# Cross-attention: the softmax maxima go into Q's rows by block transpose and DMA instead of TensorE and ScalarE

## The diff under test

The negated maxima are split into two float32r parts instead of three bfloat16 ones; 16 columns of a 128x32 tile hold them. VectorE turns that tile in blocks of 32x32, SyncE stores it to DRAM, and after that store has landed two loads (one per half of the partitions) put the rows into Q's operand. Unit M and its ScalarE copies are gone, the first score of a quad waits for the loads, and the K rows have 51 instead of 52 rows. The finds lead by 20 steps instead of 18. SyncE's order is new: maxima of a quad stand between the loads of Q and K.

```diff
-NEGS = 3
+NEGS = 2
+BLOCK = 32
-LINKS = 5
+LINKS = 4
-LEAD = 18
+LEAD = 20
...
-    + [(SC * q + 10, "M", (q + 1) % QUADS, (q + 1) // QUADS) for q in range(QUADS)]
...
+        neg_scratch = nc.dram_tensor("neg_scratch", (QUADS, BLOCK, P), F32, kind="Internal").ap()
-        neg_rest = sb("neg_rest", [P, QUAD * TC])
-        neg_parts = sb("neg_parts", [P, QUAD * TC, NEGS], BF16)
+        neg_parts = sb("neg_parts", [P, BLOCK], F32R)
+        neg_turned = sb("neg_turned", [P, BLOCK])
...
+            def load_neg(n, q):
+
+                sp.wait_ge(max_turned, QUADS * n + q + 1)
+                wait(sp, neg_in[q], 2 * DMA * n)
+                sp.dma_start(neg_scratch[q].rearrange("r (i t) -> i r t", i=P // BLOCK), neg_turned[:, :])                  .then_inc(neg_stored[q], DMA)
+                sp.wait_ge(neg_stored[q], DMA * (n + 1))
+                rows = neg_scratch[q].rearrange("(p a s) t -> a p (s t)", a=2, s=2 * TC)
+                for par in range(2):
+                    row = TILE * par + NEG_ROW
+                    sp.dma_start(q_rows[row:row + NEGS, n % 2, 2 * q:2 * q + 2, :].bitcast(F32)
+                                   .rearrange("p h t -> p (h t)"), rows[par, 0:NEGS]).then_inc(neg_in[q], DMA)
...
                 if exists(b + 1):
                     load_q(b + 1)
-                    for q in range(QUADS - 1):
-                        load_k(b + 1, q)
+                for q in range(QUADS):
+                    if exists(b) and q < QUADS - 1:
+                        load_neg(b, q + 1)
+                    if exists(b + 1) and q == 1:
+                        load_k(b + 1, 0)
+                        load_k(b + 1, 1)
+                    if exists(b + 1) and q == 2:
+                        load_k(b + 1, 2)
+                if exists(b + 1):
+                    load_neg(b + 1, 0)
...
-                elif kind == "M":
-                    pe.wait_ge(max_parts, QUADS * n + index + 1)
-                    for m in range(2 * TC):
-                        for par in range(2):
-                            first = TILE * par + NEG_ROW
-                            mm = nc.tensor.matmul(side[first:first + NEGS, P * m:P * (m + 1)],
-                                                  neg_parts[:, TC * (2 * (m // TC) + par) + m % TC, :],
-                                                  ident_bf[:, :], start=True, stop=True)
...
                 if c == 0 and half == 0:
-                    pe.wait_ge(taken["M"], QUADS * b + q + 1)
+                    pe.wait_ge(neg_in[q], 2 * DMA * (b + 1))
...
-                elif kind == "M":
-                    act.wait_ge(full["M"], PER["M"] * n + index + 1)
-                    for par in range(2):
-                        rows = slice(TILE * par + NEG_ROW, TILE * par + NEG_ROW + NEGS)
-                        last = nc.scalar.activation(
-                            q_rows[rows, n % 2, 2 * index:2 * index + 2, :].rearrange("p h t -> p (h t)"),
-                            side[rows, :], ACT.Copy)
-                    last.then_inc(taken["M"], 1)
...
-                nc.vector.tensor_reduce(piece_max[:, q % 2, TC * j + c, piece:piece + 1], found[:, at % FOUND_BANKS, 0:width],
+                nc.vector.tensor_reduce(piece_max[:, q % 2, TC * (2 * (j % 2) + j // 2) + c, piece:piece + 1], found[:, at % FOUND_BANKS, 0:width],
...
                 else:
-                    nc.vector.tensor_tensor(neg_parts[:, :, 2], neg_rest[:, :], neg_parts[:, :, 1],
-                                            ALU.subtract).then_inc(max_parts, 1)
+                    if quad > 0:
+                        dve.wait_ge(neg_stored[(quad - 1) % QUADS], DMA * ((quad - 1) // QUADS + 1))
+                    nc.vector.transpose(neg_turned[:, :], neg_parts[:, :].bitcast(F32)).then_inc(max_turned, 1)
```

More of the change, by code:

```diff
@@ L178, in xattn_kernel @@
         ident = sb("ident", [P, P])
-        ident_bf = sb("ident_bf", [P, P], BF16)
         gamma_c = sb("gamma_c", [P, DC])
@@ L217, in xattn_kernel @@
         max_chain = sem("max_chain")
-        max_parts = sem("max_parts")
+        max_turned = sem("max_turned")
+        neg_stored = [sem(f"neg_stored{q}") for q in range(QUADS)]
+        neg_in = [sem(f"neg_in{q}") for q in range(QUADS)]
         inverted = sem("inverted")
@@ L247, in xattn_kernel @@
         ident_ready = sem("ident_ready")
-        ident_bf_ready = sem("ident_bf_ready")
         audio_pad = sem("audio_pad")
@@ L455, in later_setup @@
                 mm.then_inc(full["MT"], 1)
-                pe.wait_ge(ident_bf_ready, 1)
                 pe.wait_ge(dve_ready, 1)
@@ L767, in _ @@
             nc.vector.memset(minus_half[:, :], -0.5)
+            nc.vector.memset(neg_parts[:, :].bitcast(F32), 0.0)
             nc.vector.memset(v_rows[64:P, SC - 1], 0.0)
@@ L771, in _ @@
             dve.wait_ge(ident_ready, 1)
-            nc.vector.tensor_copy(ident_bf[:, :], ident[:, :]).then_inc(ident_bf_ready, 1)
             def search(b, q, n, at):
@@ L790, in split_max @@
                     return
+                dve.wait_ge(max_chain, (LINKS - 1) * quad + link)
+                width = QUAD * TC
                 if link == 1:
[L792 to L795, removed]
+                    nc.vector.tensor_copy(neg_parts[:, 0:width], neg_max[:, :]).then_inc(max_chain, 1)
                 elif link == 2:
[L797 to L800, removed]
-                else:
-                    nc.vector.tensor_tensor(neg_parts[:, :, 2], neg_rest[:, :], neg_parts[:, :, 1],
-                                            ALU.subtract).then_inc(max_parts, 1)
+                    nc.vector.tensor_tensor(neg_parts[:, width:2 * width], neg_max[:, :],
+                                            neg_parts[:, 0:width].bitcast(F32), ALU.subtract).then_inc(max_chain, 1)
+                else:
+                    if quad > 0:
+                        dve.wait_ge(neg_stored[(quad - 1) % QUADS], DMA * ((quad - 1) // QUADS + 1))
+                    nc.vector.transpose(neg_turned[:, :], neg_parts[:, :].bitcast(F32)).then_inc(max_turned, 1)
             def split_weights():
```

## The computation

```python
a = layer_norm(audio_kv, ln_gamma, ln_beta)
Q = (x @ Wq.T).reshape(B, Tt, HEADS, HEAD_DIM).transpose(0, 2, 1, 3)
K = (a @ Wk.T).reshape(B, Ta, HEADS, HEAD_DIM).transpose(0, 2, 1, 3)
V = (a @ Wv.T).reshape(B, Ta, HEADS, HEAD_DIM).transpose(0, 2, 1, 3)
scores = einsum('bhtd,bhsd->bhts', Q, K) * HEAD_DIM ** -0.5
attn = softmax(where(mask, scores, -inf), axis=-1)
out = einsum('bhts,bhsd->bhtd', attn, V).transpose(0, 2, 1, 3).reshape(B, Tt, D)
return x + tanh(gate) * (out @ Wo.T)
```

## Where the time went without the edit

| | before |
|---|---|
| time, median of 3 (lowest, highest) | 949.36 us (937.25, 950.92) |
| profiled execution, its own time | 947.19 us |
| its span | 945.4 us |
| TensorE busy | 896.3 us (95%) |
| VectorE busy | 699.2 us (74%) |
| ScalarE busy | 654.6 us (69%) |
| TensorE idle ahead of its matmuls of the finds, on VectorE | 10.1 us |
| TensorE idle ahead of its matmuls of the scores, on ScalarE | 5.3 us |
| M units: TensorE matmuls, ScalarE copies | 256 of 0.22 us, 64 of 0.59 us |
| chain that ended last: TensorE, VectorE | 76%, 15% |

### Profiler output for the unedited kernel

The page is one execution under the profiler, slowest core; times in us unless marked ns, Lnnn a source line. Parts: engine busy times, 40 slices in busy tenths (PEclk is TensorE's granted clock), DMA queues, the critical chain, the costliest instruction groups (busy, mean ns, idle before and its releaser), DMA issues.

```text
span 945.4 us, 20312 instructions
## 1 busy us (share of the span) xinstructions
PE 896.3 (95%) x7773; PEld 561.0 (59%) x7773; DVE 699.2 (74%) x1709; ACT 654.6 (69%) x1225; POOL 158.1 (17%) x169
## 2 busy tenths in 40 slices
PE   4599999999999999999999999999999999999997
PEld 3465566655656556665666556665566656666554
DVE  7467977688776986779776887867877797767840
ACT  4405787768777695767877696775967778676774
POOL 6500320024001230013100240022300132000000
PEclk9758999999999999999999999997999999999999
DMA  4594307542475406733175424753167430734000
GB/s 150 87 155 98 57 10 108 127 77 57 57 109 117 93 3 93 149 55 78 14 108 122 88 47 63 101 123 71 20 84 151 62 79 6 111 47 76 2 2 12
DMA packets 45409, 72.54 MB, mean 77 GB/s; under 512 B 8808, under 2 KB 39032, under 8 KB 45312
## 3 DMA queue, kind: packets, MB, share of 16 engines
q1 hardware_dynamic: 44624, 71.24, 42.4%
q10 hardware_dynamic: 688, 0.00, 0.0%
HBM read 25.52 MB, written 6.34 MB: 34 GB/s over the span
## 4 chain that ended last, share of the span: by engine, by line
PE 76%; DVE 15%; ACT 5%; issue 3%; DMA 1%; POOL 0%; SPq 0%; ACTq 0%; DVEq 0%; POOLq 0%
PE found L596 20%; PE mixed L613 19%; PE sides L320 16%; PE scores L575 12%; DVE piece_max L779 9%; DVE audio L330 3%; ACT probs L749 2%; PE sides L557 2%; PE sides L509 2%; PE scores L320 2%; PE sides L530 1%; DVE bn L853 1%; ACT q_rows L733 1%; DMA audio<-in_ctx 1%; PE sides L544 1%
## 5 line engine op out<-in xcount | busy, mean ns | idle before, releaser
L779 DVE TENSOR_REDUCE piece_max<-found 128x1 f32<-128x400 f32 (+2 forms) x1024 | 547.1, 566 | 136.2 <-PE found L596 128.3
L749 ACT ACTIVATE probs<-scores 128x512 f32<-128x512 f32 x832 | 454.2, 598 | 141.7 <-PE scores L575 141.0
L596 PE MATMUL found<-k_rows,q_rows 52*128 52x400 f32 (+1 forms) x1024 | 366.3, 403 | 19.1 <-DVE piece_max L779 10.1
L575 PE MATMUL scores<-q_rows,k_rows 52*128 52x256 f32 x1664 | 337.2, 318 | 6.0 <-ACT probs L749 5.3
L596 PEld LDWEIGHTS found<-k_rows,q_rows 52*128 52x128 f32 x1024 | 191.4, 189 | 207.3 <-DVE piece_max L779 127.8
L613 PE MATMUL mixed<-probs,v_rows 128*17 128x256 f32 x3328 | 267.4, 389 | 0.4 <-ACT probs L749 0.4
L575 PEld LDWEIGHTS scores<-q_rows,k_rows 52*128 52x128 f32 x1664 | 221.6, 187 | 32.6 <-ACT probs L749 22.7
L613 PEld LDWEIGHTS mixed<-probs,v_rows 128*17 128x17 f32 x3328 | 59.3, 95 | 70.1 <-issue 34.4
L724 ACT ACTIVATE v_rows<-sides,mask_c 128x256 f32<-128x256 f32 (+1 forms) x96 | 40.8, 472 | 66.0 <-PE sides L320 48.3
L979 POOL COPY v_rows<-mask_c 128x32 f32<-128x32 f32 (+1 forms) x56 | 14.0, 259 | 425.1 <-PE mixed L613 425.0
L819 DVE TENSOR_TENSOR k_parts<-sides,k_parts 128x400 fp32r<-128x400 f32 (+2 forms) x60 | 34.5, 575 | 50.4 <-ACT k_parts L713 50.4
(11 more groups left out here) (100 smaller groups left out, 739.8 us busy)
## 6 DMA issues: line engine op xcount, KB each, us to landing
k_rows<-k_parts SPq DMA_DIRECT2D x384, 100.1 KB
audio<-in_ctx SPq DMA_DIRECT2D x24, 512.0 KB, 5.5
q_rows<-q_scratch SPq DMA_DIRECT2D x48, 128.0 KB, 4.3
q_scratch<-q_parts SPq DMA_DIRECT2D x8, 512.0 KB, 3.0
text<-in_x SPq DMA_DIRECT2D x8, 256.0 KB, 6.7
residual<-in_x SPq DMA_DIRECT2D x8, 256.0 KB, 2.9
out_dram<-result SPq DMA_DIRECT2D x8, 256.0 KB, 2.2
k_rows<-bias_scratch SPq DMA_DIRECT2D x64, 13.0 KB
```

The lines of the kernel that those rows point to most:

```text
L575: mm = nc.tensor.matmul(scores[:, at % SCORE_BANKS, T * j:T * (j + 1)], k_rows[first:first + ALL_ROWS, 2 * q + j, P * c:P * (c + 1)], q_ro ...
L596: nc.tensor.matmul(found[:, at % FOUND_BANKS, 0:hi - lo], q_rows[first:first + ALL_ROWS, b % 2, pair, P * c:P * (c + 1)], k_rows[first:fir ...
L749: nc.scalar.activation(probs[:, k % PROBS, 2 * T * half:2 * T * (half + 1)], scores[:, at % SCORE_BANKS, :], ACT.Exp)\
L779: nc.vector.tensor_reduce(piece_max[:, q % 2, TC * j + c, piece:piece + 1], found[:, at % FOUND_BANKS, 0:width], AX.X, ALU.max).then_inc(f ...
```

## Forecast, written ahead of the run

TensorE, busy 95% of the span, was taken as the bound; 7 x 10 = 70 us lost against 23 us saved gave 47 us slower, about 996 us, taken as 990 us, between 955 and 1025 us.

## Timing with the edit

The edit cost 7.8% of the run time.

| | before | after |
|---|---|---|
| time, median (lowest, highest) | 945.43 us (937.25, 950.92) | 1021.71 us (1009.19, 1021.99) |
| profiled execution's span | 945.4 us | 1020.1 us |
| TensorE busy | 896.3 us (95%) | 924.6 us (91%) |
| ScalarE busy | 654.6 us (69%) | 619.8 us (61%) |
| mean granted clock of TensorE | 0.966 | 0.899 |

The changed kernel is slower: ratio 1.0782, 95% interval 1.0660 to 1.0904. By the medians this is 76 us. The median before is now of four executions, hence 945 us instead of 949.

The account below looks back on a forecast made before the run.

Parts of the forecast that it names:

- Quad 1's stand: At quad 1's first score, TensorE waits about 7 us for maxima queued behind six Q loads, in seven batches.
- The landing of 2.2 us: Time taken for the maxima's store, and again for their two loads, to land after issue, from the small store's landing.
- Quad 3's stand: At quad 3's first score, TensorE waits about 3 us for maxima queued behind two quads' K loads, in seven batches.
- The saving of 23 us from the M units and ScalarE's copies: 32 M units leave TensorE, some 19 us; 64 ScalarE copies go, given 4 us because ScalarE is busy only 69%.
- the others catch up: Other engines catch up while TensorE stands, so the forecast is taken as 990 us instead of about 996 us.

## Afterwards

### Why the prediction was right in direction and short in size

The main cause of the 76 us: quad 1's maxima stand behind the next batch's Q loads in SyncE's program order, so TensorE stands, waiting for the maxima, 6.6 to 7.7 us at quad 1's first score in seven batches, and runs the 15 us behind at a granted clock of 0.51 to 0.71. With the maxima of quad 1 put ahead of the Q loads and nothing else changed the kernel took 943.84 us, 0.9990 (0.9955 to 1.0026) of the kernel before, where the changed kernel takes 1.0782.

- **Quad 1's stand: right in size, in part by luck.** The prediction read from the trace before that the Q loads' issue ends at 328.50 and the score starts at 327.47, and gave about 7 us in seven batches, 49 us. The trace after has 48.7 us. Inside it errors cancel: the store took 4.1 to 5.3 us from its issue to the loads' (2.6 were taken), the two loads 1.84 us from their issue to the score (3.2 were taken), and in one batch after the Q loads end 0.03 us behind the score's due time (356.62 against 356.59) instead of 1 us. The landing of 2.2 us, taken as a small store's, was that of the result's store, of 256 KB; the maxima's store has 16 KB.
- **Quad 3's stand: right in place, four times too large as a wait, and near in sum by luck.** 3 us in each of seven batches, 21 us, were forecast; five waits of 0.2 to 1.5 us came, 5.5 us in all. In one batch after, the maxima's store was issued at 416.35, behind the K loads, and its loads at 418.75, after 2.4 us; store and loads together took about 4 us of the 5.8 that the prediction took; and quad 3's first score in the trace before starts at 383.55, not at 382.96, where a K load is issued. What the prediction left out is the clock behind these waits: from quad 3's first score to the next batch's first score the four batches with a wait of 1.1 to 1.5 us took 32.1 to 32.2 us, the other three 28.5, so some 15 us more were lost. With quad 1's maxima moved ahead of the Q loads and quad 3's ahead of the second K load, and no wait there, all seven took 28.4 to 28.5 us.
- **The saving of 23 us from the M units and ScalarE's copies: near in the batches, too large for the whole.** In that same kernel with both quads' maxima moved, a batch without a fall of the clock takes 106.9 us from its first score to the next batch's (409.89 to 516.75), where the kernel before takes 109.3 (412.27 to 521.56): some 2.4 us less, about 20 us in eight. But the first score of all comes 4.4 us later, at 85.95 us instead of 81.56, a term that the prediction did not have, and the kernel as a whole is 1.5% (0.8 to 2.3%) faster than before, some 14 us. That run holds the other parts of the change too, the lead of 20 among them, so it does not measure the saving alone.
- **The missing term: the clock. This is the step that failed.** The prediction's sum counted a stand as the time that TensorE waits, and then took 6 us off because the others catch up. What follows a stand is dearer, not cheaper: the granted clock of the 15 us behind the seven stands is 0.59 on average, where the kernel before has 1.00, and 661 matmuls run in these seven times 15 us. With 54 matmuls of 128 rows run during the wait, and the maxima as late as ever, the clock stayed at 1.00, 910 matmuls ran in the seven stretches behind, and the kernel took 983.61 us, 38 us less than with an empty stand. In the two profiled executions, 35 us apart, 26 us of this lie between quad 1's first score and quad 2's (224.0 and 197.7 us in seven batches) and 8 us between quad 3's and the next batch's (214.0 and 205.9), where the waits were 0.9 us at most with the filling.

So the medians split the 78 us between the changed kernel and the same with quad 1's maxima moved into 38 that the filling with a clock of 1.00 gives back (1021.71 - 983.61) and 40 for the stands (983.61 - 943.84). The profiled executions split their 86 us into 35 and 51; that of the kernel with quad 1's maxima moved is the fastest of its ten, and the seven waits alone are 48.7 us. Forecast were 70 lost and 23 saved, taken as 990 us; 1021.71 us came, within the range and near its upper end.

The Trainium skill's page TensorE: Matmul & The Clock Gate, section "HAM oscillation — how this bites in real kernels", describes a kernel whose matmuls wait for DMA between bursts, drop to half clock and lose half of the time spent there. The traces here agree that the half clock follows such waits and costs time, but not on the price. An estimate by that half, from the granted clock of 0.59, is 105 x (1 - 0.59) = 43 us behind quad 1's seven stands. Measured, the stretches from quad 1's first score to quad 2's were 26 us longer than with the clock at 1.00 (224.0 and 197.7 us), and the measurement decides.

The page DMA: Bandwidth & Descriptors of the Trainium skill, section "Queues, rings and completion order", states that a DMA's semaphore increment lands only after every earlier write from the same DMA engine. The store's 4.1 to 5.3 us behind the Q loads against 2.0 us without them agree with that; no run here takes it apart from other reasons for the delay.

### What to carry to other kernels

Where one engine issues all transfers in program order, read each new transfer's place by what waits ahead of it: not how long it takes, but when the queue comes to it, and when its reader starts. The two short dependent DMAs cost TensorE no wait at quad 1 once the store was issued 10 us ahead of the score (315.80 against 325.81). Where TensorE is the bound, as here, price a stand twice, as the wait and as the stretch at half clock behind it. The second price need not shrink with the first: behind waits of 1.1 to 1.5 us at quad 3 it was some 3.6 us each (32.1 against 28.5), behind those of 6.6 to 7.7 us at quad 1 26 us in seven, 3.8 each.

### What the runs showed of the hardware that was not expected

In a stand of 6.6 us TensorE's granted clock was 0.78 on average, and behind it 0.53 over 15 us in which TensorE was busy throughout. Behind four waits of only 1.1 to 1.5 us it was 0.66 over 15 us. Keeping TensorE busy was not enough: 48 matmuls of 51 rows by 256 columns filled a stretch of 7.2 us, and the clock there was 0.76 and behind it 0.66; with 54 matmuls of 128 rows by 256 columns in 6.7 us it was 1.00 in both. The two fillings differ in rows, number and operands, and no run takes these apart. The clock also fell where TensorE had not stood: with quad 1's maxima moved, one batch of seven has 0.77 behind quad 1's first score, with no wait above 0.33 us there, and in the kernel before it was 0.50 from 640 to 648 us, behind two waits of 0.31 and 0.30 us. Why it fell there is not shown.
